# Seven block products in place of eight for up and gate in a routed feed-forward kernel

**Profile.** The page is one execution under the profiler, slowest core; times in us unless marked ns, Lnnn a source line. Parts: engine busy times, 40 slices in busy tenths (PEclk is TensorE's granted clock), DMA queues, the critical chain, the costliest instruction groups (busy, mean ns, idle before and its releaser), DMA issues.

```text
span 2737.4 us, 35338 instructions
## 1 busy us (share of the span) xinstructions
PE 2701.6 (99%) x12428; PEld 2234.0 (82%) x12428; DVE 1285.1 (47%) x1793; ACT 930.6 (34%) x1166; POOL 0.2 (0%) x4
## 2 busy tenths in 40 slices
PE   6999999999999999999999999999999999999999
PEld 5888888888888888888888888888888888999898
DVE  5444444444444443444444444434444344555565
ACT  3333323333333332333323333323333323333444
POOL 0000000000000000000000000000000000000000
PEclk9999999999999999999999999999999999999999
DMA  4323323323232333232333233333223323343454
GB/s 168 103 90 103 105 96 108 100 93 111 96 99 101 96 100 108 96 108 84 108 101 101 97 108 96 100 98 106 98 91 102 106 96 101 124 130 127 139 178 154
DMA packets 79086, 295.91 MB, mean 108 GB/s; under 512 B 8912, under 2 KB 9040, under 8 KB 78928
## 3 DMA queue, kind: packets, MB, share of 16 engines
q1 hardware_dynamic: 78912, 295.24, 33.1%
q10 hardware_dynamic: 144, 0.28, 0.0%
HBM read 261.93 MB, written 33.55 MB: 108 GB/s over the span
## 4 chain that ended last, share of the span: by engine, by line
PE 98%; DVE 1%; DMA 0%; issue 0%; ACT 0%; SPq 0%; DVEq 0%; ACTq 0%
PE y_ps L278 9%; PE y_ps L280 9%; PE y_ps L279 9%; PE up_ps L278 9%; PE gate_ps L278 9%; PE up_ps L280 9%; PE up_ps L279 9%; PE gate_ps L280 9%; PE gate_ps L279 9%; PE o_ps L280 5%; PE o_ps L278 5%; PE o_ps L279 5%; PE a_ps L278 1%; PE a_ps L279 1%; PE a_ps L280 1%
## 5 line engine op out<-in xcount | busy, mean ns | idle before, releaser
L375 ACT ACTIVATE w_hi<-w_raw 128x1536 fp32r<-128x1536 f32 x283 | 419.8, 1483 | 260.5 <-PE y_ps L280 258.3
L547 DVE TENSOR_TENSOR w_lo<-w_raw,w_hi 128x1536 fp32r<-128x1536 f32 x283 | 495.7, 1752 | 0.0
L621 DVE SCALAR_TENSOR_TENSOR hid<-gate_ps,w_bias,silu 128x512 f32<-128x512 f32 (+2 forms) x280 | 197.0, 704 | 602.2 <-PE gate_ps L280 602.2
L278 PE MATMUL up_ps<-x_hi,w_hi 128*128 128x512 f32 (+2 forms) x1120 | 420.9, 376 | 11.9 <-DVE x_lo L558 10.9
L278 PE MATMUL y_ps<-hid_hi,w_hi 128*128 128x512 f32 (+2 forms) x1120 | 420.0, 375 | 1.0 <-DVE hid_lo L627 1.0
L279 PE MATMUL up_ps<-x_lo,w_hi 128*128 128x512 f32 (+2 forms) x1120 | 420.3, 375 | 0.0
L280 PE MATMUL up_ps<-x_hi,w_lo 128*128 128x512 f32 (+2 forms) x1120 | 420.3, 375 | 0.0
L280 PE MATMUL y_ps<-hid_hi,w_lo 128*128 128x512 f32 (+2 forms) x1120 | 420.0, 375 | 0.0
L278 PE MATMUL gate_ps<-x_hi,w_hi 128*128 128x512 f32 (+2 forms) x1120 | 419.8, 375 | 0.1
L279 PE MATMUL y_ps<-hid_lo,w_hi 128*128 128x512 f32 (+2 forms) x1120 | 419.6, 375 | 0.0
L279 PE MATMUL gate_ps<-x_lo,w_hi 128*128 128x512 f32 (+2 forms) x1120 | 419.6, 375 | 0.0
(11 more groups left out here) (99 smaller groups left out, 2589.4 us busy)
## 6 DMA issues: line engine op xcount, KB each, us to landing
w_raw<-we_dram SPq DMA_DIRECT2D x285, 771.0 KB, 4.4
x_raw<-xt_dram SPq DMA_DIRECT2D x132, 256.5 KB
out<-o_sb SPq DMA_DIRECT2D x128, 256.0 KB, 4.8
l_raw<-l_dram SPq DMA_DIRECT2D x1, 1792.0 KB, 9.2
con_b<-con_b_dram ACTq DMA_DIRECT2D x1, 272.0 KB, 2.9
con_a<-con_a_dram SPq DMA_DIRECT2D x1, 129.0 KB, 2.8
cond_sb<-cond_dram SPq DMA_DIRECT2D x1, 8.0 KB, 3.1
```

The source lines that it names most:

```text
L278: nc.tensor.matmul(ps, left_hi, right_hi, start=start, stop=False)
L375: nc.scalar.activation(w_hi[:, n % RING, :], w_raw[:, n % 2, 0:BIAS], ACT.Copy).then_inc(w_hi_ok, 1)
L547: nc.vector.tensor_tensor(w_lo[:, n % RING, :], w_raw[:, n % 2, 0:BIAS], w_hi[:, n % RING, :], ALU.subtract).then_inc(w_ok, 1)
L621: nc.vector.scalar_tensor_tensor(out=hid[:, j % 2, 0:n * S], in0=gate_ps[:, 0:n * S], scalar=w_bias[:, j % RING, 1:2], in1=silu[:, j % 2, ...
```

**Starting point.**

| kernel before | value |
|---|---|
| median of 3 runs | 2737.14 us |
| the profiled execution's own span | 2737.4 us |
| TensorE (PE) busy | 2701.6 us (99%), 12428 matmuls |
| VectorE (DVE) busy | 1285.1 us (47%) |
| ScalarE (ACT) busy | 930.6 us (34%) |
| GpSimd (POOL) busy | 0.2 us |
| mean transfer rate | 108 GB/s |
| PE's share of the chain that ended last | 98% |

**Task.**

```python
expert = jnp.argmax(cond_8, axis=-1)
up = jnp.einsum('bsd,bhd->bsh', x, W_up[expert]) + b_up[expert][:, None, :]
gate = jnp.einsum('bsd,bhd->bsh', x, W_gate[expert]) + b_gate[expert][:, None, :]
hidden = jax.nn.silu(up) * gate
x = x + jnp.einsum('bsh,bdh->bsd', hidden, W_down[expert]) + b_down[expert][:, None, :]

out = jnp.einsum('btc,oc->bto', x, W_base) + b_base
h = jnp.einsum('btc,erc->bter', x, As)                 # E = 8, R = 16
x = x + out + jnp.einsum('bter,eor,be->bto', h, Bs, cond_8) * 2.0
```

**Modification.** Only tiles of four batches change. Their up and gate outputs form a 2x2 block matrix: {gate, up} x {first two batches, last two}; the inner dimension of 512 is cut in two halves as well. In place of the 8 block products, 7 are made (Winograd's form of Strassen's scheme), each of two chunks of 128 x 256 tokens, so 42 matmuls of 256 columns stand where 24 of 512 stood. Four sums of weight blocks (S1 to S4, 256 columns each) are made per slice on GpSimd, and four sums of token blocks (T1 to T4, 512 columns each) per tile, in slices 6 and 7. ScalarE and VectorE split seven weight blocks per slice in place of four, and seven token blocks per tile in place of four. Partial results come together on the way: `pair_sb`, `five` and `half` are copied out of PSUM by ScalarE, and VectorE adds for the two halves of gate and for the second half of up. The ring of split weights for up and gate is two deep in place of four, one slice ahead; down's stays four deep. In four-batch tiles outputs come in slices 2, 4 and 6 and behind slice 7 (before: slices 2, 3, 4 and behind slice 7), and y is summed at the start of the next tile. The core of the diff, in order: constants, SyncE's loop over slices, GpSimd's program, TensorE's block product, and the four-batch tile on TensorE, ScalarE and VectorE. `split_block`, `weights_first`, `weights_rest` and `weights_down` each take the high part on ScalarE and the low part on VectorE of one token block (512 columns) or of 1024, 768 and 512 weight columns.

```diff
+QW = D // 2
+W_A11, W_A12, W_S1, W_S2, W_S3, W_S4, W_A22, W_DOWN = (QW * k for k in range(8))
+W_A21 = W_S4
+W_BIAS = W_DOWN + D
+W_FIRST = W_S3
+W_ROW = W_BIAS + NBIAS
+X_B11, X_B21, X_B22, X_T1, X_T2, X_T3, X_T4 = range(7)
+NX = 7
...
-RING = 4
-AHEAD = RING - 1
-LOAD = AHEAD + 2
+RING = 2
+DRING = 4
+LOAD = 3
...
+OUT_AT = {2: 0, 4: 1, 6: 2}
...
+                    sp.wait_ge(wb_ok, NJ * t + j + 2)
+                    sp.wait_ge(wd_ok, NJ * t + j + 2)
...
+            def add_weights(t, j, tokens):
+                if tokens is not None and j == NJ - 2:
+                    pool.wait_ge(x_in, 16 * G * (t + 2))
+                    pool.wait_ge(x_ok[X_T4], t + 1)
+                if tokens is not None and j == NJ - 1:
+                    pool.wait_ge(t_sum_ok, 4 * tokens + 1)
+                landed, count = slice_landed(t, j)
+                pool.wait_ge(landed, count)
+                r, s = j % 2, NJ * t + j
+                def part(at):
+                    return w_raw[:, r, at:at + QW]
+                nc.gpsimd.tensor_tensor(part(W_S1), part(W_A21), part(W_A22), ALU.add).then_inc(s1_ok, 1)
+                nc.gpsimd.tensor_tensor(part(W_S3), part(W_A11), part(W_A21), ALU.subtract)
+                if tokens is not None and j == NJ - 1:
+                    add_tokens(nc.gpsimd, tokens, 2)
+                    pool.wait_ge(t_sum_ok, 4 * tokens + 3)
+                pool.wait_ge(s1_ok, s + 1)
+                nc.gpsimd.tensor_tensor(part(W_S2), part(W_S1), part(W_A11), ALU.subtract).then_inc(s2_ok, 1)
+                if tokens is not None and j == NJ - 1:
+                    add_tokens(nc.gpsimd, tokens, 3)
+                pool.wait_ge(s2_ok, s + 1)
+                nc.gpsimd.tensor_tensor(part(W_S4), part(W_A12), part(W_S2), ALU.subtract).then_inc(s4_ok, 1)
+                if tokens is not None and j == NJ - 2:
+                    add_tokens(nc.gpsimd, tokens, 0)
+                    add_tokens(nc.gpsimd, tokens, 1)
+            def whole(t, tail):
+                for j in range(NJ):
+                    add_weights(t, j, None if tail else t + 1)
+            last, _, _ = routed(pool)
+            whole(0, False)
+            with pool.Fori(1, last[G]) as t:
+                whole(t, False)
+            whole(last[G], True)
...
+            def blocks(ps, j, at, q, first):
+                for k in range(2):
+                    w, x = slice(at + k * P, at + (k + 1) * P), slice(k * HALF, (k + 1) * HALF)
+                    ins = product(ps[:, 0:HALF], w_hi[:, j % RING, w], w_lo[:, j % RING, w], x_hi[:, q, x],
+                                  x_lo[:, q, x], first and k == 0, k == 1, True)
+                return ins
...
+            def whole(t, back, tail):
+                for j in range(NJ):
+                    s = NJ * t + j
+                    def x_there(q):
+                        if j == 0:
+                            pe.wait_ge(x_ok[q], t + 1)
+                    pe.wait_ge(wa_ok, s + 1)
+                    pe.wait_ge(pair_sb_ok, s)
+                    x_there(X_B21)
+                    blocks(pair_ps, j, W_A12, X_B21, True).then_inc(pair_ok, 1)
+                    pe.wait_ge(silu_ok, s)
+                    x_there(X_B11)
+                    blocks(up_ps, j, W_A11, X_B11, True).then_inc(chain1_ok, 1)
+                    pe.wait_ge(gate2_ok, s)
+                    x_there(X_T1)
+                    blocks(gate_ps, j, W_S1, X_T1, True).then_inc(prod5_ok, 1)
+                    pe.wait_ge(gate1_ok, s + 1)
+                    x_there(X_T2)
+                    blocks(up_ps, j, W_S2, X_T2, False).then_inc(chain6_ok, 1)
+                    if j >= 1:
+                        down_wait(t, j - 1)
+                        down_part(G, j - 1, 0)
+                        down_part(G, j - 1, 1)
+                    pe.wait_ge(half_ok, s + 1)
+                    pe.wait_ge(wb_ok, s + 1)
+                    x_there(X_T3)
+                    blocks(up_ps, j, W_S3, X_T3, False).then_inc(chain7_ok, 1)
+                    if j >= 1:
+                        down_part(G, j - 1, 2)
+                        down_part(G, j - 1, 3).then_inc(down_ok, 1)
+                    pe.wait_ge(up2_ok, s + 1)
+                    x_there(X_B22)
+                    blocks(gate_ps, j, W_S4, X_B22, False).then_inc(gate_ok, 1)
+                    x_there(X_T4)
+                    blocks(up_ps, j, W_A22, X_T4, False).then_inc(up_ok, 1)
+                    if back is not None and j == 1:
+                        lora_a(back, G)
+                    if back is not None and j in OUT_AT:
+                        outputs(back, G, OUT_AT[j], False)
+                if back is not None:
+                    outputs(back, G, G - 1, False)
+                down(t, G, NJ - 1, back)
...
+            def whole(t, back, tail):
+                for j in range(NJ):
+                    s = NJ * t + j
+                    k = (j + 1) % NJ
+                    plain = tail and k == 0
+                    bias = w_bias[:, j % DRING, :]
+                    if back is not None and j == 0:
+                        split_y(back, G, range(1))
+                    act.wait_ge(pair_ok, s + 1)
+                    nc.scalar.activation(pair_sb[:, :], pair_ps[:, 0:HALF], ACT.Identity,
+                                         bias=bias[:, 1:2]).then_inc(pair_sb_ok, 1)
+                    if j:
+                        split_hid(t, j - 1)
+                    if back is not None and j == 0:
+                        split_y(back, G, range(1, 2))
+                    act.wait_ge(prod5_ok, s + 1)
+                    nc.scalar.activation(five[:, :], gate_ps[:, 0:HALF], ACT.Copy).then_inc(five_ok, 1)
+                    act.wait_ge(chain6_ok, s + 1)
+                    nc.scalar.activation(half[:, :], up_ps[:, 0:HALF], ACT.Identity,
+                                         bias=bias[:, 1:2]).then_inc(half_ok, 1)
+                    if plain:
+                        plain_gate(t + 1, k)
+                    else:
+                        weights_first(s + 1, k)
+                    if back is not None and j == 0:
+                        split_y(back, G, range(2, DC))
+                    if back is not None and j == 2:
+                        split_a(back, G)
+                    if j == NJ - 1:
+                        act.wait_ge(x_in, 16 * G * (t + 2))
+                        if tail:
+                            split_x(t + 1, G, X_B21)
+                            split_x(t + 1, G, X_B11)
+                        else:
+                            split_block(t + 1, X_B21)
+                            split_block(t + 1, X_B11)
+                    act.wait_ge(up2_ok, s + 1)
+                    nc.scalar.activation(silu[:, j % 2, HALF:N], up2[:, :], ACT.Silu, bias=bias[:, 0:1])
+                    if not plain:
+                        weights_rest(s + 1, k)
+                    weights_down(k)
+                    if j == NJ - 1:
+                        if tail:
+                            split_x(t + 1, G, X_T1)
+                        else:
+                            split_block(t + 1, X_T1)
+                            split_block(t + 1, X_T2)
+                    act.wait_ge(up_ok, s + 1)
+                    nc.scalar.activation(silu[:, j % 2, 0:HALF], up_ps[:, 0:HALF], ACT.Silu,
+                                         bias=bias[:, 0:1]).then_inc(silu_ok, 1)
+                    if back is None and 2 <= j < 2 + L_PARTS:
+                        split_l1(j - 2)
+                split_hid(t, NJ - 1)
+                if tail:
+                    split_x(t + 1, G, X_B22)
+                    plain_up(0)
+                else:
+                    for q in (X_T3, X_B22, X_T4):
+                        split_block(t + 1, q)
...
+            def whole(t, back, tail):
+                for j in range(NJ):
+                    s = NJ * t + j
+                    k = (j + 1) % NJ
+                    plain = tail and k == 0
+                    if back is not None and j == 0:
+                        sums(back, G, range(2))
+                    dve.wait_ge(chain1_ok, s + 1)
+                    dve.wait_ge(pair_sb_ok, s + 1)
+                    nc.vector.tensor_tensor(gate[:, j % 2, 0:HALF], up_ps[:, 0:HALF], pair_sb[:, :],
+                                            ALU.add).then_inc(gate1_ok, 1)
+                    if back is not None and j == 0:
+                        sums(back, G, range(2, DC))
+                    if j:
+                        split_hid(t, j - 1)
+                    if back is not None and j == 1:
+                        for d in range(DC):
+                            y_low(back, G, d)
+                    if back is not None and j == 2:
+                        weigh_a(back, G)
+                    if back is not None and j - 1 in OUT_AT:
+                        drain_output(back, OUT_AT[j - 1], o_ps)
+                    dve.wait_ge(five_ok, s + 1)
```

(162 more changed lines are left out.)

251 lines of the change are left out of this document (154 added, 97 removed).

**Outcome.** The kernel now needs 6.9% more time.

The kernel after takes 2927.86 us (median of 4 runs, 2921.33 to 2932.12) against 2737.07 us for the kernel before on the same chip: a ratio of 1.0694, 95% interval 1.0679 to 1.0709. The change costs 191 us. It lies 8 us above the upper end of the forecast's range.

A forecast was written before the change was run, and what follows sets the result against it. TensorE was taken to bound the kernel. From 2737 us, 194 us of stalls against 161 saved gave +33, and a third of 65 us for GpSimd's sums was added: 2785 us predicted, range 2650 to 2920.

The forecast's parts named there:

- TensorE bounds the kernel; half the columns, half the time: Up and gate on TensorE, per four-batch slice: 5.60 us before, 4.85 us after, with 256-column matmuls at 115.5 ns.
- The serial chain stalls TensorE by 7.2 us per tile: TensorE waits for VectorE's serial run after slices 0, 3, 5, in slice 0 and at a tile's end: 194 us.
- GpSimd's sums delay VectorE's run at a slice's end: Sums might delay VectorE by 0.48 us in five places per tile, 65 us in all; a third was taken.
- the forecast's bad case: GpSimd's sums delay VectorE's run by one 256-column instruction (0.48 us) in each of five places: 65 us more.
- the saving: Up and gate's shorter matmul time on TensorE: 0.75 us per four-batch slice, 161 us in all.
- The strongest way to the other side: Stalls in four-batch tiles are overstated, 3 us per tile are left: 2737 - 161 + 81 = 2657 us.

**Why the prediction was wrong.**

The direction was right, 2785 us was forecast and 2928 measured, and the range (to 2920) did not hold it.

- **Main cause.** The kernel is slower because TensorE, busy without a gap before, now waits within each slice for results of VectorE and ScalarE. It loses 10.9 us in each of the 25 inner four-batch tiles (all but the first and the last), 272 us, and 30.5 us in the first, against about 142 us of matmul time saved. 6.85 us of the 10.9 come from the serial chain through VectorE and ScalarE, and 4.0 us from GpSimd's sums, which block VectorE's instructions with two SBUF inputs in that chain (0.8 of these 4.0 is the lower clock that the longer stalls bring with them). With the sums cut to one column the kernel took 2820.15 us in place of 2927.86.
- **TensorE bounds the kernel; half the columns, half the time: right, slightly off in size.** Six 256-column matmuls took 0.705 us in four-batch tiles, 117.5 ns each, where the two-batch tiles had shown 115.5. Up and gate take 42 x 117.5 ns = 4.94 us in place of 24 x 233 ns = 5.59: 0.66 us per slice, 142 us and not 161.
- **The serial chain stalls TensorE by 7.2 us per tile, 194 us in all: right in the inner tiles and in the sum, not in the first tile.** With one-column sums, the chain is seen by itself: 6.85 us in an inner tile, but 21.3 us in the first, where no product of the second layer fills a gap. That kernel was 83 us above the kernel before; with the 142 us saved put back, and 33 us for the start and the small tiles taken off, the chain is about 192 us. By place in an inner tile, forecast against measured: slice 0 1.9 and 2.56; slices 1, 4 and 6 1.1 each and 1.00, 0.82, 0.82; the tile's end 2.0 and 1.30; 0.12 each in slices 2, 3 and 5 were not forecast. Moving a single link, down's low part, behind hid_lo of the next slice took the kernel from 2927.86 to 2868.48 us with the full sums, and from 2820.15 to 2757.9 with one-column sums.
- **GpSimd's sums delay VectorE's run at a slice's end by a third of 0.48 us in five places of a tile, 22 us: the step that failed, by size.** It is 108 us by the run with one-column sums: 4.0 us per inner tile and 9.2 in the first. In the run at a slice's end (weight splits of 768 and 512 columns, hid, hid_lo) not one but two or three instructions meet a sum ahead of slices 4 and 6: the sums are issued back to back when the weights land, the two engines alternate, and in slices 4 and 6 the landing fell just on VectorE's run. The split of 512 columns (d_lo) went from 0.68 to 1.28 us where overlapped, hid from 0.68 to 1.30, and slices 4 and 6 lost 1.85 and 1.89 us each. Even the full 65 us of the forecast's bad case, one 256-column instruction in each place, was short. The Trainium skill (SBUF — State Buffer, Who interferes with whom), cited in the forecast, holds that a VectorE instruction with two SBUF inputs and a GpSimd instruction that reads SBUF exclude each other, and not one that only writes. The runs agree: 0.68 against 1.28 us for two SBUF inputs, 0.42 in both cases with one operand in PSUM, and 2821.3 us for the kernel in which GpSimd fills the same places with memsets and reads one column.
- **The tiles of three and two batches: left out of the sum.** The forecast counted 216 four-batch slices and nothing else, but the ring of split weights went from four slices to two for all tiles. The stretch of the small tiles grew from 432.8 to 461.7 us, 29 us, and stayed between 461 and 463 in all variants. 20.1 us of it are TensorE's seven waits for w_lo, the low parts of the weights, of which the kernel before had none. Nearly all of the rest is the clock: its mean granted value in this stretch was 0.996 before and 0.978 after, about 2 us lost against 10. The start, from the span's start to the first tile's first matmul, grew from 24.1 to 29.1 us (27.9 with one-column sums).
- **The sum, redone:** 2737 - 142 + 192 (chain) + 108 (sums) + 29 (small tiles) + 4 (start) = 2928 us. The chain's 192 is what the other terms leave of the run with one-column sums, so the sum closes by construction. The forecast's 2785 lacked 86 of the sums' blocking, 33 of small tiles and start, and 19 of the saving; its chain was 2 too high, and its terms (2737 + 33 + 22 = 2792) had been rounded down by 7.
- **The strongest way to the other side,** that the second layer's products hide most stalls so that 3 us per tile are left (2657 us), did not come: they hide those behind slices 1, 2, 4 and 6 (0.12 us in slices 2, 3 and 5), as the chain already allowed for. Even with one-column sums and the link moved, 4.5 us per tile stayed, and the kernel took 2757.9 us.

What stays open: with one-column sums and the link moved, 2757.9 us is still above 2737. By the traces an inner tile is then 1.0 us shorter than before, although slice 0 still loses 2.6 us in each; the rest lies in the small tiles (30 us more than before) and in the first tile (12 us more). No variant undid slice 0's stall, the first tile's or the shallower ring.

**What to carry to other kernels.**

When work is moved to an idle GpSimd, look at when its inputs arrive and at what VectorE does at that moment: here GpSimd's sums and VectorE's instructions with two SBUF inputs took turns (0.68 us became 1.28 to 1.30), so the price is up to one GpSimd instruction for each VectorE instruction in the run, and it is paid in full if that run is what the bounding engine waits for. Saving work on the bounding engine by splitting it into products that need each other's results trades throughput for a chain; add up the chain from the slice's end and compare it with the products that can fill the gap. And count what the change takes from the stretches that it doesn't aim at: with the shallower ring, tiles that otherwise do the same took 29 us more (no variant put the ring back, but the new waits are for the split weights), and the first tile, which has nothing to fill the gaps with, took 23 us more.

**What the runs showed of the hardware.**

- GpSimd's add of two 256-column f32 operands takes 0.74 us undisturbed, and one column 0.19 us; a memset of 255 columns takes 0.31.
- The small copy of biases (128x6, one SBUF input) is touched as well: 0.16 us alone and 0.44 in the mean where a sum overlapped it by more than 0.1 us, 0.29 beside memsets and one-column sums. One-column sums without memsets left it at 0.16, so it is the one instruction here that memsets disturb. The Trainium skill (SBUF — State Buffer, Who interferes with whom) counts copies among the instructions that can take both of VectorE's ports and then contend with GpSimd; this agrees with it.
- The stalls cost a second time. The windows of the kernel after around one stall, with the granted clock third from the end:

```profile
541.80:545.20 3.40, 1.77 (x9) 1.48 (x10) 2.20 (x4) 1.72 (x4) 0.02 (x1) 0.98 0.46 111
545.20:548.60 3.40, 3.40 (x12) 2.91 (x12) 0.40 (x2) 0.61 (x1) 1.08 (x2) 0.52 0.53 198
548.60:552.00 3.40, 3.40 (x22) 3.01 (x21) 2.96 (x5) 2.25 (x4) 2.85 (x3) 1.00 0.00 0
```

After a stretch in which TensorE was busy for 1.77 of 3.40 us, the granted clock fell to 0.52, the level of 1.2 GHz, and TensorE started 12 matmuls in 3.4 us; then the full 2.4 GHz came back. The mean granted clock of the run is 0.998 before, 0.988 after and 0.995 with one-column sums. If TensorE had needed every microsecond, 0.988 against 0.995 would be 21 us (an estimate), so at most that part of the 108 us is the clock's. It goes with the longer stalls: in the 25 inner tiles the lower clock cost 0.8 us per tile in the kernel after, in slices 4 and 6, and nothing with one-column sums.
